# Row maxima of a chain of attentions carried in two bf16 parts instead of three

### What does this kernel compute?

```python
H = 16; D = C // H; scale = 1.0 / math.sqrt(D)
att = jnp.einsum('bhtd,bhsd->bhts', q, k) * scale
att = jnp.where(causal[None, None], att, -jnp.inf)      # L1: a given mask, L2: one per element, cross: none
att = jax.nn.softmax(att, axis=-1)                      # subtracts each row's maximum
sa = _merge(jnp.einsum('bhts,bhsd->bhtd', att, v)) @ W_aproj + b_aproj
```

### What was edited?

For these five attentions the negated maximum is kept in two bf16 parts: `negate` has two operations instead of four, the part of `nm_parts` is 2 x 16 columns per query tile instead of 3 x 16, with a zeroed pad of two tiles instead of one so that the transpose still reads 96 columns, `nm_t` has 32 rows instead of 48, and two rows instead of three stand below the 96 in the stacks. The parts of q and k (`PARTS`) stay three. From each DVE list `negate.*.2` and `negate.*.3` are dropped; no other unit's place changes.

```diff
 PARTS = 3
+SHIFT = 2
...
-            negate.own.1/1.14401 negate.own.2/1.14949 negate.own.3/1.15492 negate_t.own.0/1.18282 split_rest_k.other.0/1.24964
+            negate.own.1/1.14401 negate_t.own.0/1.18282 split_rest_k.other.0/1.24964
...
-                sp.dma_start(qstack[key][KS:KS + PARTS, :, :], nm_t[key][:, :]).then_inc(nm_rows[key].sem, 16)
+                sp.dma_start(qstack[key][KS:KS + SHIFT, :, :], nm_t[key][:, :]).then_inc(nm_rows[key].sem, 16)
...
-                nc.gpsimd.memset(kstack[key][KS:KS + PARTS, :, :], 1.0).then_inc(setup_g, 1)
+                nc.gpsimd.memset(kstack[key][KS:KS + SHIFT, :, :], 1.0).then_inc(setup_g, 1)
...
-                nc.gpsimd.memset(nm_parts[key][:, QT, :, :], 0.0).then_inc(setup_g, 1)
+                nc.gpsimd.memset(nm_parts[key][:, QT:QT + 2, :, :], 0.0).then_inc(setup_g, 1)
...
-                    if j == 1:
-                        ins = v.tensor_tensor(f, f, pt[:, :, 0, :], ALU.subtract)
-                    elif j == 2:
-                        ins = v.tensor_copy(pt[:, :, 1, :], f)
-                    else:
-                        ins = v.tensor_tensor(pt[:, :, 2, :], f, pt[:, :, 1, :], ALU.subtract)
+                    ins = v.tensor_tensor(pt[:, :, 1, :], f, pt[:, :, 0, :], ALU.subtract)
...
-                v.tensor_copy(nm_t[key][:, :], bank_of(u)[0:PARTS * H, 0:T // 2].bitcast(BF16)).then_inc(d_done.sem, 1)
+                v.tensor_copy(nm_t[key][:, :], bank_of(u)[0:SHIFT * H, 0:T // 2].bitcast(BF16)).then_inc(d_done.sem, 1)
...
-                if w.new(negate_step, ("negate", key, 3)):
-                    pe.wait_ge(negate_step.sem, w.value(negate_step, ("negate", key, 3)))
+                if w.new(negate_step, ("negate", key, 1)):
+                    pe.wait_ge(negate_step.sem, w.value(negate_step, ("negate", key, 1)))
...
-                    ins = nc.tensor.transpose(bank[0:2 * PARTS * H, t * P // 2:(t + 1) * P // 2].bitcast(BF16),
-                                              parts[:, t * PARTS * H:(t + 2) * PARTS * H], identb[:, :])
+                    ins = nc.tensor.transpose(bank[0:3 * SHIFT * H, t * P // 2:(t + 1) * P // 2].bitcast(BF16),
+                                              parts[:, t * SHIFT * H:(t + 3) * SHIFT * H], identb[:, :])
...
-                at, kq = stack_place(heads[0]), slice(0, KS + PARTS)
+                at, kq = stack_place(heads[0]), slice(0, KS + SHIFT)
...
-    each(KEYS, "nm_parts", [P, QT + 1, PARTS, H], BF16)
-    each(KEYS, "nm_t", [PARTS * H, T], BF16)
+    each(KEYS, "nm_parts", [P, QT + 2, SHIFT, H], BF16)
+    each(KEYS, "nm_t", [SHIFT * H, T], BF16)
```

More of the change, by code:

```diff
@@ L102 @@
             scores_max.other.2/2.57880 scores_max.other.1/2.59253 scores_max.other.7/2.60626 scores_max.other.0/2.61999
-            negate.other.0/2.64852 negate.other.1/2.66676 negate.other.2/2.67623 negate.other.3/2.69719 negate_t.other.0/2.74488
+            negate.other.0/2.64852 negate.other.1/2.66676 negate_t.other.0/2.74488
             project_v.other.0/3.23547 probs_v.other.0/3.42974 probs_v.other.1/3.44527 heads_rec.other.0/3.48064
@@ L166 @@
             scores_max.own.0/1.03282 scores_max.own.13/1.04988 scores_max.own.5/1.06694 scores_max.own.14/1.08400
-            scores_max.own.2/1.11580 scores_max.own.11/1.13286 negate.own.0/1.15248 negate.own.1/1.15751 negate.own.2/1.16253
-            negate.own.3/1.16756 negate_t.own.0/1.18265 project_v.own.0/1.18729 split_rest_k.other.0/1.20226
+            scores_max.own.2/1.11580 scores_max.own.11/1.13286 negate.own.0/1.15248 negate.own.1/1.15751
+            negate_t.own.0/1.18265 project_v.own.0/1.18729 split_rest_k.other.0/1.20226
             mask_scores.own.1/1.26491 mask_scores.own.2/1.27887 mask_scores.own.3/1.29282 mask_scores.own.7/1.30678
@@ L176 @@
             scores_max.other.0/2.64428 scores_max.other.5/2.66306 scores_max.other.2/2.68925 negate.other.0/2.72511
-            negate.other.1/2.74174 negate.other.2/2.81011 negate.other.3/2.84852 negate_t.other.0/2.90492
+            negate.other.1/2.74174 negate_t.other.0/2.90492
             project_v.other.0/3.21119 probs_v.other.0/3.36405 probs_v.other.1/3.37834 heads_rec.other.0/3.40659
@@ L230 @@
             scores_max.own.0/1.10485 scores_max.own.5/1.18145 scores_max.own.7/1.23406 scores_max.own.2/1.29087
-            negate.own.0/1.31564 negate.own.1/1.32083 negate.own.2/1.32601 negate.own.3/1.33120 negate_t.own.0/1.35307
+            negate.own.0/1.31564 negate.own.1/1.32083 negate_t.own.0/1.35307
             mask_scores.own.2/1.46873 mask_scores.own.0/1.48885 mask_scores.own.5/1.50325 mask_scores.own.1/1.51765
```

### What did one profiled run look like?

One profiled execution on the slowest core, in us unless ns is written; L12 is line 12 of the kernel. 1 busy time (PEld: TensorE's weight loads), 2 busy tenths in 40 slices (PEclk: granted clock), 3 DMA queues, 4 the chain that ended last, 5 costly groups with the idle time before them and its releaser, 6 DMA issues. The chain is left out here.

```text
span 4385.8 us, 99261 instructions
## 1 busy us (share of the span) xinstructions
PE 4260.8 (97%) x33536; PEld 3436.5 (78%) x33536; DVE 3663.2 (84%) x12709; ACT 2547.7 (58%) x6753; POOL 1590.0 (36%) x2709
## 2 busy tenths in 40 slices
PE   5999999999999899999999999999999999999998
PEld 3788888888887677777777777778888888888886
DVE  4899999999997899999999999967777777777774
ACT  2556656566565545455454554536676767676765
POOL 3445454454452234444444444431222222222222
PEclk8999999999999999999999999999999999999999
DMA  5555455554553544545444454433222222222220
GB/s 172 147 154 161 133 151 153 140 161 138 149 157 114 152 132 137 141 127 163 133 146 132 133 149 124 135 98 84 62 78 61 79 61 79 61 77 63 72 66 9
DMA packets 406443, 513.40 MB, mean 117 GB/s; under 512 B 133808, under 2 KB 373936, under 8 KB 384432
## 3 DMA queue, kind: packets, MB, share of 16 engines
q1 hardware_dynamic: 398544, 496.82, 39.7%
q10 hardware_dynamic: 7392, 10.24, 0.7%
HBM read 266.30 MB, written 236.72 MB: 115 GB/s over the span
## 5 line engine op out<-in xcount | busy, mean ns | idle before, releaser
L816 ACT ACTIVATE probs_own<-bank 128x384 f32<-128x384 f32 (+2 forms) x1280 | 644.6, 569 | 80.0 <-DVE bank L1065 41.7
L723 ACT ACTIVATE ht<-bank,columns_l 128x256 f32<-128x256 f32 x384 | 197.2, 569 | 729.4 <-PE bank L1242 726.3
L625 POOL TENSOR_SCALAR veps<-meanvar 128x2 f32<-128x2 f32 x256 | 63.9, 249 | 1357.1 <-DVE meanvar L966 1357.1
L1189 PE MATMUL bank<-ht,w_ff 128*128 128x256 f32 x2048 | 489.8, 382 | 2.7 <-ACT ht L723 1.6
L1189 PE MATMUL bank<-w_ff,ffh 128*128 128x256 f32 x2048 | 475.7, 380 | 0.0
L1046 DVE DVE_READ_ACCUMULATOR2_ANT nmf_own<- 128x1 f32 x3072 | 433.5, 141 | 0.0
L1189 PEld LDWEIGHTS bank<-w_ff,ffh 128*128 128x128 f32 x2048 | 378.7, 190 | 49.4 <-issue 1.2
L1046 DVE CUSTOM_DVE_ANT_0 bank<-bank,mask_rows 128x256 f32<-128x256 f32 x1024 | 398.8, 457 | 21.2 <-PE bank L1189 21.1
L1189 PEld LDWEIGHTS bank<-ht,w_ff 128*128 128x128 f32 x2048 | 369.6, 190 | 50.0 <-ACT ht L723 2.8
L1189 PE MATMUL bank<-kstack_own,qstack_own 96*128 96x256 bf16 (+2 forms) x3072 | 370.1, 248 | 27.2 <-DMA kstack_own<-k_parts 18.7
L881 ACT ACTIVATE probs_other<-bank,negmax 128x120 f32<-128x120 f32 x1024 | 356.6, 383 | 59.6 <-DVE negmax L1169 59.6
(11 more groups left out here) (164 smaller groups left out, 10138.4 us busy)
## 6 DMA issues: line engine op xcount, KB each, us to landing
qstack_own<-q_parts SPq DMA_DIRECT2D x96, 768.0 KB, 5.7
kstack_own<-k_parts SPq DMA_DIRECT2D x64, 768.0 KB, 7.3
qstack_other<-q_parts SPq DMA_DIRECT2D x64, 768.0 KB, 5.9
q_parts<-q_parts_own SPq DMA_DIRECT2D x96, 384.0 KB, 2.5
q_parts<-q_parts_own SPq DMA_DIRECT2D x96, 256.0 KB, 2.3
k_parts<-k_parts_own SPq DMA_DIRECT2D x64, 384.0 KB, 2.9
q_parts<-other_parts SPq DMA_DIRECT2D x64, 384.0 KB, 2.5
other_words<-k_parts SPq DMA_DIRECT2D x64, 360.0 KB, 3.3
```

The costliest lines, as they stand in the source:

```text
L625: nc.gpsimd.tensor_scalar(veps[key][:, :], meanvar[key][:, :, 1], r["norms"][key]["eps"], None, ALU.add).then_inc(veps_ready.sem, 1)
L723: return nc.scalar.activation(out, in_, ACT.Identity, scale=scale, bias=bias)
L816: nc.scalar.activation(probs[key][0:rows, j % a.slots, 0:n], bank_of(u)[0:rows, 0:n], ACT.Exp, scale=a.scale).then_inc(a_done.sem, 1)
L1189: return nc.tensor.matmul(out, lhsT, rhs, start=first, stop=True, skip_group_check=True)
```

### How long did it take before?

| | |
|---|---|
| time, median of 3 runs | 4388.47 us (4386.96 to 4390.33) |
| span of the profiled execution | 4385.8 us |
| mean granted clock of TensorE | 0.989 of full speed |
| PE busy | 4260.8 us, 97% (33536 matmuls) |
| PE weight loads busy | 3436.5 us, 78% |
| DVE (VectorE) busy | 3663.2 us, 84% (12709 instructions) |
| ACT (ScalarE) busy | 2547.7 us, 58% |
| POOL (GpSimd) busy | 1590.0 us, 36% |

### What did the forecast say?

TensorE was taken to bound the kernel nearly everywhere, VectorE at a few places. Waits of 8 us plus 3 to 5 us from handovers and start, about 12 together, took 4388.5 to 4376 us; range 4362 to 4387 in 8 of 10.

### What happened to the run time?

Change in run time: -0.27%.

The kernel with two parts takes 4375.63 us (median of 11 runs, 4369.4 to 4380.39) against 4386.96 us before (median of 11 runs beside them, 4384.81 to 4390.33). The ratio is 0.9973, 95% interval 0.9964 to 0.9982: 11.3 us less, 7.9 to 15.8 by the interval. The profiled execution took 4378.89 us, one of the slower of its kind; its span is 4377.0 us.

A forecast was written before the change was run, and what follows sets the result against it.

The forecast's parts named there:

- TensorE bounds the kernel and nearly all of VectorE's removed work falls on slack: Steady stretch, 300 to 400 us: PE busy 99.72 of 100; nearly all of 56 us removed falls on an engine with slack.
- The row copy and its transfer shrink (32 rows for 48), and no term of the sum is given to them: After the split of the maxima: row copy and transfer go from 48 rows to 32, with no saving in us assigned.
- The gain is TensorE's wait for the maxima, each wait shortened by two operations: Before the transposes of the maxima: each TensorE wait ends two VectorE operations, about 0.4 us, sooner.
- Of the waits 8 us count: Weight loads before the transposes: 38 idle stretches at 0.4 us give 15 us at most, of which 8 are counted.
- The handovers between passes and the start add 3 to 5 us, since there the removed work of some ten attentions adds up: VectorE-limited handovers between passes and the slow-clock start: removed work of some ten attentions adds up to 3 to 5 us.
- The sum, 8 + 4 = 12 us: Whole kernel: shortened waits plus handovers and start save about 12 us, 4388.5 to 4376 us.
- The other side: the next wait ends where it ended, and only 2 to 3 us come off: Waits after the transposes end unchanged, hidden waits were never real: 4386 us; no change (within 0.2%) had chance 0.38.

### Why was the prediction right?

It said 4376 us, 12 us less, and 4375.63 was measured, 11.3 us less. The main cause is a wait of TensorE in the first attention of the second of the three passes over the elements (l0, l1, l2). The two-part kernel with four VectorE operations per split again took 4387.9 us when the transposes waited for the fourth and 4379.69 us when they waited for the second, and nothing else differed between the two. The mechanism was forecast; how the 12 us are made up was partly luck. By the prediction's steps:

- **TensorE bounds the kernel and nearly all of VectorE's removed work falls on slack.** Right as far as it can be measured. The two-part kernel with its two removed operations put back per split, but behind the point that releases the transposes, took 4379.69 us at a ratio of 0.9972 (0.9962 to 0.9983) to its kernel before. The change's own ratio is 0.9973. VectorE was busy 3660.6 us there and 3620.6 us in the kernel after: those 40 us of VectorE's work bought nothing beyond intervals that are some 4 to 5 us wide to each side.
- **The row copy and its transfer shrink (32 rows for 48), and no term of the sum is given to them.** Right for the main cause. With the smaller copy kept and the wait for four operations put back the kernel took 4387.9 us, ratio 0.9993 (0.9985 to 1.0002), and l1 went at the old pace, 1227.88 us for 27 elements. Outside that stretch the weight loads' waits for the transferred rows fell from 5.3 us in 10 stretches to 2.0 us in 2; what that is worth in time was not tested alone.
- **The gain is TensorE's wait for the maxima, each wait shortened by two operations.** Right, and this is the main cause of the measured outcome. In the first attention of l1 the weight load of the transposes sat idle 13.4 us before 27 elements, 0.50 us each, and in the changed kernel never; the pace there fell by 0.343 us per element, from 1227.81 to 1218.54 us for 27. Over the 32 elements of the pass that would be 11.0 us, of 11.3 measured. Shortening these 32 of the 160 splits alone, in the kernel before, gave 4376.29 us, ratio 0.9965 (0.9952 to 0.9977).
- **Of the waits 8 us count.** This term was mis-sized: it measured about 11 us. The prediction took 38 idle stretches of the weight loads at 0.4 us, 15 us, and halved it because part of a stretch hides under the matmul still running. Each wait of l1's first attention gave 0.343 us, nearly the two operations (0.181 and 0.192 us). The table of waits sums over the run; asked by stretch it shows that 27 of the 38 stand at the same place of consecutive elements, where they cannot be chance and can be counted nearly in full.
- **The handovers between passes and the start add 3 to 5 us, since there the removed work of some ten attentions adds up.** Not shown, neither the size nor the reason. Taken off the measured 11.3 us (7.9 to 15.8), the 11.0 us of l1 leave 0.3; yet the kernel with short splits everywhere but in l1's first attention was 5.7 us (1.8 to 9.7) faster than the kernel before, of which l0 explains about 1. The profiled executions cannot decide it: the start was 5.62 us longer in that of the changed kernel, but the start varies by up to 4.1 us and the handover from l1 to l2 by up to 3.1 us between executions of one program. What the traces do show is that outside 1600 to 2800 us the idle time of the weight loads before the transposes fell from 18.7 us in 11 stretches to 12.5 us in 8. At an equal clock of 0.87 the handover took 300.50 and 300.31 us where all transposes wait for two operations, 302.36 and 302.19 where they wait for four. That is two executions against two, 1.9 us, and it goes with the release, not with the work. At a clock of 0.91 no such difference shows: the kernel before took 299.26 us, and the one with short splits everywhere but in l1's first attention 299.41. It was not tested further.
- **The sum, 8 + 4 = 12 us.** That it came within 1 us of the measured 11.3 is luck in part: its larger term was 3 us too small, and by subtraction the other was too large by about as much, though no run fixes its size.
- **The other side: the next wait ends where it ended, and only 2 to 3 us come off.** It did not come so in l1. TensorE is busy 1198.11 of 1200 us there after the change, 1194.94 before, and no other wait of the weight loads took the place of the one that went: the three largest were 28.4, 22.1 and 14.8 us before and are 28.7, 22.4 and 15.4 after. The transposes of l0 and l2 had no wait to lose between the handovers: 24 elements of l2 take 1062.56 us before and 1062.71 after, 24 of l0 1007.54 and 1006.36.

What stays open: why the kernel with short splits everywhere but in l1's first attention measured 0.9987 (0.9978 to 0.9996). Besides about 1 us of l0, the shorter waits for the transposes at the handovers, the shorter waits for the transferred rows, VectorE's removed work there and the clock of those runs remain, and no run parts them.

### What carries over to other kernels?

On a kernel bound by one engine, price a removed operation of another engine by the wait it ends, and find that wait by stretch: a few tenths of a microsecond before the same instruction in every element of one pass carried the main gain here, while 40 us of VectorE's work put back behind the release cost nothing that could be measured. If an operation cannot be dropped, move it behind the semaphore that releases the bounding engine; here that gave the same gain with the work still there. Compare stages of two traces by the issue times of a transfer that comes once per element: in the steady stretch of l1 that repeated to 0.01 us per element, while the whole times of the changed kernel spread by 11 us. At the start and the handovers it resolves little, for there two executions of one kernel lay up to 3 or 4 us apart.

### What did the runs show of the hardware?

- Idle stretches of the weight loads that end with "issue" can be real waits for a semaphore. In the first attention of l1, the second pass, each was 0.50 us long and its removal gave 0.343 us of pace. The waits of the matmuls (PE) name none of them: in the timeline of one, the matmul record before ends at 2015.25 us, 0.14 before the transposes' matmul, while the weight loads stood idle for 0.51.
- The granted clock of the start is not a property of the program. The kernel with short splits everywhere but in l1's first attention had 0.84 of full speed from 60 to 160 us in one execution and 0.88 in another, and they were 4.1 us apart by the seventh element; full speed is 2.4 GHz and the lower of the two levels 1.2 GHz, and the figures are means of the two over the stretch. The Trainium skill, in "TensorE: Matmul & The Clock Gate", Part 1, says that how many matmuls at the start run slow varies from run to run of one kernel; the two mean clocks, 0.84 and 0.88, agree with that, though the slow matmuls were not counted.
- A VectorE operation on 32 elements per partition took a median of 181 ns as a cast and 192 ns as a subtraction, while the subtraction and multiplication that norms 256 elements took 407 to 409 ns: an eighth of the elements for nearly half of the time. The Trainium skill, in "VectorE: DVE Perf Modes", section on the TRN2 errata, says that operations reading SBUF pay a fixed cost per instruction, and gives (N+151)/0.96 ns for a float32 add of N = 512 and 2048. Carried down to N = 32 that is an estimate of 191 ns; the trace agrees, with medians of 192 and 193 ns for the subtractions.
- Issuing the transfer of the maxima took 0.73 us with 48 rows of the source and 0.62 us with 32.
